# Two stores in the middle of a streaming kernel as a transfer of 120 partitions and one of 8

### What is the reference?

```python
def _L0_conv_ref(x, w1, b1, w2, b2):
    n, c, h, w = x.shape
    xf = x.reshape(n, c, h * w)
    logits = jnp.einsum('ncs,c->ns', xf, w1) + b1
    attn = jax.nn.softmax(logits, axis=-1)
    pooled = jnp.einsum('ncs,ns->nc', xf, attn)
    ctx = jnp.einsum('oc,nc->no', w2, pooled) + b2
    return x + ctx[:, :, None, None]
```

### What was edited?

Stores 42 and 82 (the third group of samples 5 and 10) are issued as two transfers, the first of partitions 0 to 119 and the second of partitions 120 to 127, both on SyncE and both on the slot's semaphore. The count that SyncE waits for takes both in. All else stays.

```diff
+    PARTS = ((0, 120), (120, P))
+
+    def store_in_parts(j):
+        return j in (5 * GROUPS + PER, 10 * GROUPS + PER)
...
     def stores_signalled(j):
-        return DONE * sum(PER if store_in_pieces(i) else 1 for i in range(j % SLOTS, j + 1, SLOTS))
+        return DONE * sum(2 if store_in_pieces(i) or store_in_parts(i) else 1 for i in range(j % SLOTS, j + 1, SLOTS))
...
+                elif store_in_parts(j):
+                    wait_added(n, g * PER + PER - 1)
+                    for lo, hi in PARTS:
+                        sp.dma_start(out_v[lo:hi, n, :, g * GROUP:(g + 1) * GROUP],
+                                     xs[lo:hi, s]).then_inc(slot_stored[s], DONE)
                 else:
                     wait_added(n, g * PER + PER - 1)
                     sp.dma_start(out_v[:, n, :, g * GROUP:(g + 1) * GROUP], xs[:, s]).then_inc(slot_stored[s], DONE)
```

### Where does the old version spend its time?

The page is one execution under the profiler, slowest core; times in us unless marked ns, Lnnn a source line. Parts: engine busy times, 40 slices in busy tenths (PEclk is TensorE's granted clock), DMA queues, the critical chain, the costliest instruction groups (busy, mean ns, idle before and its releaser), DMA issues.

```text
span 1291.0 us, 8284 instructions
## 1 busy us (share of the span) xinstructions
PE 1005.1 (78%) x2204; PEld 443.3 (34%) x2204; DVE 999.8 (77%) x1747; ACT 580.1 (45%) x785; POOL 646.8 (50%) x198
## 2 busy tenths in 40 slices
PE   9989787878778697786887778777788787878740
PEld 5434333324233343333333333332333333333320
DVE  6989887888679777887868787787777877878660
ACT  2355453535435354453544445444353543545441
POOL 0075653908438092470925619175290752908437
PEclk9989898998989989898988989989799887998875
DMA  9989999999999999999999999999999999999969
GB/s 360 419 328 402 426 425 421 426 421 427 424 427 427 427 426 427 428 422 425 427 426 428 426 427 428 426 427 427 428 426 426 427 426 424 416 425 425 425 277 405
DMA packets 76351, 537.69 MB, mean 416 GB/s; under 512 B 5136, under 2 KB 5392, under 8 KB 15888
## 3 DMA queue, kind: packets, MB, share of 16 engines
q1 hardware_dynamic: 75344, 536.89, 99.3%
q10 hardware_dynamic: 960, 0.26, 0.1%
HBM read 268.70 MB, written 268.44 MB: 416 GB/s over the span
## 4 chain that ended last, share of the span: by engine, by line
DMA 52%; DVE 23%; PE 10%; issue 7%; POOL 6%; ACT 1%; SPq 0%; POOLq 0%; DVEq 0%
DMA xs<-in_x_dram 26%; DMA out_dram<-xs 25%; PE logits L203 8%; DVE products L299 8%; DVE exps L299 6%; DVE logits L290 6%; POOL xs L179 6%; DVE xs L333 3%; PE mapped L214 2%; DVE products L314 0%; POOLq L55 0%; ACT exps L243 0%; ACT xs L255 0%; DVE context L326 0%; SPq L134 0%
## 5 line engine op out<-in xcount | busy, mean ns | idle before, releaser
L203 PE MATMUL logits<-xs,neg_w 128*128 128x512 f32 x2048 | 972.2, 635 | 127.5 <-DMA xs<-in_x_dram 127.5
L179 POOL TENSOR_SCALAR xs<-xs,context 128x1024 f32<-128x1024 f32 x192 | 646.2, 3383 | 635.3 <-DVE context L326 635.3
L203 PEld LDWEIGHTS logits<-xs,neg_w 128*128 128x128 f32 x2048 | 411.0, 204 | 675.9 <-issue 490.5
L243 ACT ACTIVATE exps<-logits,neg_max 128x1024 f32<-128x1024 f32 x256 | 285.0, 1113 | 583.3 <-DVE logits L290 583.3
L290 DVE TENSOR_SCALAR_CACHE_REDUCE logits<-logits,neg_b 128x1024 f32<-128x1024 f32 x256 | 329.7, 1288 | 211.8 <-PE logits L203 211.8
L255 ACT ACTIVATE xs<-xs,context 128x1024 f32<-128x1024 f32 x256 | 285.4, 1137 | 99.1 <-DVE context L326 99.1
L299 DVE SCALAR_TENSOR_TENSOR products<-xs,exps 128x1024 f32<-128x1024 f32 x256 | 318.3, 1243 | 0.6
L299 DVE SCALAR_TENSOR_TENSOR exps<-xs,exps 128x1024 f32<-128x1024 f32 x256 | 313.7, 1226 | 0.0
L214 PE MATMUL mapped<-pooled,w2T 128*128 128x1 f32 x128 | 29.4, 351 | 113.2 <-DVE products L314 113.2
L214 PEld LDWEIGHTS mapped<-pooled,w2T 128*128 128x128 f32 x128 | 28.5, 328 | 126.0 <-issue 126.0
L333 DVE TENSOR_SCALAR xs<-xs,context 128x1024 f32<-128x1024 f32 x64 | 70.0, 1154 | 0.6
(11 more groups left out here) (15 smaller groups left out, 13.4 us busy)
## 6 DMA issues: line engine op xcount, KB each, us to landing
out_dram<-xs SPq DMA_DIRECT2D x126, 2048.0 KB, 27.5
xs<-in_x_dram SPq DMA_DIRECT2D x110, 2048.0 KB, 24.5
xs<-in_x_dram SPq DMA_DIRECT2D x35, 1024.0 KB, 23.0
out_dram<-xs SPq DMA_DIRECT2D x4, 1024.0 KB, 4.8
xs<-in_x_dram SPq DMA_DIRECT2D x2, 512.0 KB, 5.0
xs<-in_L_conv_w_dram ACTq DMA_DIRECT2D x1, 256.0 KB, 10.5
neg_w<-in_L_conv_w_dram ACTq DMA_DIRECT2D x1, 1.0 KB, 4.3
neg_b<-in_L_conv_b_dram ACTq DMA_DIRECT2D x1, 0.5 KB, 6.7
```

The lines of the kernel that those rows point to most:

```text
L179: nc.gpsimd.tensor_scalar(resident(n, k, 1), resident(n, k, 1), context[:, n % ROUND, 1:2], None, ALU.add).then_inc(second_half_added, 1)
L203: last = nc.tensor.matmul(logits[:, c % LOGIT_BUFS, b * BANK:(b + 1) * BANK], neg_w1[:, h:h + 1].to_broadcast([P, P]), resident(n, k, h, b ...
L243: nc.scalar.activation(exps[:, c % EXP_BUFS, :], logits[:, c % LOGIT_BUFS, :], ACT.Exp, bias=neg_max[:, n % ROUND, k:k + 1], scale=-1.0, a ...
```

### What were the times without the change?

| what | value |
|---|---|
| time, median of 3 runs | 1290.34 us (1289.5 to 1292.37) |
| the profiled execution's own time | 1292.81 us |
| its span | 1291.0 us |
| bytes over the DMA engines | 537.69 MB, mean 416 GB/s |
| busy share of TensorE (matmul), VectorE, ScalarE, GpSimd | 78%, 77%, 45%, 50% |
| mean granted TensorE clock | 0.893 |

### What was predicted before the run?

The prediction took the kernel as bound by its transfers at 426 to 432 GB/s. It counted 6 of the 8 us lag as gained, less 1.2 us for extra bytes: 4.8 us faster, 1285.5 us, range 1280.5 to 1293.

### What happened to the run time?

The edit hardly moved the run time (+0.32%).

| what | before | after |
|---|---|---|
| time, median of 12 runs | 1292.57 us (1289.5 to 1293.98) | 1295.39 us (1293.4 to 1300.19) |
| ratio after/before | | 1.0032, 95% interval 1.0019 to 1.0044 |
| the profiled execution's own time | 1292.81 us | 1295.21 us |
| its span | 1291.0 us | 1292.6 us |

The kernel became slower by 0.32%, about 4.1 us (0.0032 x 1292.57); the medians alone lie 2.8 us apart. The runs after also spread over 7 us where those before spread over 4.5 us. The two profiled executions differ by less, 2.4 us in time and 1.6 us in span.

A forecast was written before the change was run, and what follows sets the result against it.

The forecast's parts named there:

- The skipped engine is the laggard, its lag is gone: Tail after the last load: the engine both 120-partition transfers skip is the one about 8 us behind; 6 us gained.
- one or two engines end late: Tail: most engines run dry at 1235 to 1240 us, one or two stay busy, about 8 us behind.
- fetches of instructions: Whole kernel: 0.29 MB of instruction fetches may be what put the late engines behind; no separate time given.
- The 120 partitions use 15 engines, the other 8 use eight: Stores 42 and 82: the sixteenth engine skips 4.9 us of work in each, 9.8 us in all.
- The extra bytes cost 1.2 us in all: Stores 42 and 82: the 8 partitions add 16 KB on each of eight engines, 0.6 us a store.
- SyncE's extra issues are hidden: Split stores on SyncE: the extra issues, about 0.5 us each, are hidden by the backlog.
- The way to the other side, engines that collide over a fifth of the two stores: Two split stores: nothing given back, bytes cost 1.2 us, collisions 2 us more, near 1293.5 us; chance of slower 0.19.
- a tail of 38 GB/s: After most engines run dry, 38 GB/s go on to 1245 us and beyond: sign of one or two busy engines.

### Why was the prediction wrong?

The forecast was 4.8 us faster; measured was 4.1 us slower. **The main cause: around a transfer that holds only part of the 128 partitions, packets of the DMA engines take longer.** Where the two split stores run, the rate falls from 427 GB/s to as little as 313 and 364 GB/s, for 15 and 10 us; the lost bytes are worth 3.7 us in the profiled execution. The engines are not idle then (DMA share 0.98 to 1.04). Their 8 KB packets, before all under 330 ns at the first of these places and 309 in the mean, now take in part twice that and more, 365 ns in the mean. The kernel moves 424 to 428 GB/s in nearly every slice, so little is left to make a loss good. Some of it can be: in that execution the loads were 4.3 us late behind the second dip and only 1.5 us at the end.

- *"The skipped engine is the laggard, its lag is gone", worth 6 us.* This is the step that failed. That one or two engines end late was right: of the last load's 16 shares 14 had landed by 1225.0 us, the others at 1227.9 and 1232.6. That the last of them is the one which a 120-partition transfer leaves out was a guess, and a wrong one. With only partitions 0 to 119 stored at the two places the kernel was 2.1 us slower, not 5 us faster, and its last engine still landed the last load 5.1 us behind the one before it (4.7 us before the change). With 14 stores of 120 partitions one engine had 69 us less to do, and the last engine was still 4.4 us behind. The 6 us were also too many: with the last engine's lag gone, the next ends 4.7 us earlier and not 6. Which engine is late, and why, stays open; nothing tested whether fetches of instructions put it behind.
- *The 120 partitions use 15 engines, the other 8 use eight.* Right, by the packets: leaving out the 8 partitions took 17 packets from a store, 16 of data and one for a semaphore; sending 8 partitions once more added 24, 16 of data and eight for the semaphore.
- *The extra bytes cost 1.2 us in all.* Not refuted by itself. With the whole stores kept and only 8 partitions sent a second time the kernel was 2.3 us slower, with an interval of 1.0 to 3.6 us.
- *SyncE's extra issues are hidden.* Right: 14 stores issued as two transfers each, by halves of the channels with all 128 partitions in both, gave 1291.44 us against 1292.95 us.
- *The way to the other side, engines that collide over a fifth of the two stores.* This had the effect right, and its 3.2 us are near the measured 4.1 us; the fifth was a guess, so the nearness is partly luck. It was given too little weight: its 1293.5 us lay even outside the stated range, which ended at 1293. That it is the choice of partitions and not the uneven bytes is shown by 14 stores issued as 64 and 64 partitions: equal bytes on 16 engines, and yet 290 to 306 GB/s at the first of them, where the split by channels, with as many packets, kept 421 to 423.

What exactly makes a packet take twice as long was not isolated: the runs don't tell whether engines meet at the on-chip memory or at DRAM. The Trainium skill, "SBUF — State Buffer", section "Door 1: The DMA port swizzle", says that on-chip memory has 16 ports for transfers, each serving two groups of four partitions 32 apart, and "DMA: Bandwidth & Descriptors", section "The descriptor swizzle", says that in a transfer of 128 partitions every engine stays on a port of its own. That nearly all packets take 309 ns with 128 partitions, and part of them twice that with fewer, fits this; no run here names the port of a packet. Such a port alone doesn't set the cost: of 14 stores of 120 partitions in one execution the first met 132 packets of 330 ns or more, the next eleven 3 to 40 each.

Also open is why the loss grows with repetition. Two split stores cost 4.1 us, 14 cost 76 us; there the first three samples with such a store lost 2.4 to 3.5 us each and every later one 6.1 to 7.3 us. How far the engines are out of step with one another when such a transfer comes may decide, but nothing was run that sets this on its own. The 14 stores of 120 partitions alone took 1297 us in one execution and 1369 us in another, of which no trace was kept, so no cost can be given for them.

### What carries over to other kernels?

In a kernel that runs its transfers at full rate, cut a transfer along positions or channels and keep all 128 partitions in each piece: two pieces by channels cost nothing here (14 stores, ratio 0.9988), pieces of 120 and 8 partitions cost 2 us a store, and 5.5 us when 14 stores had them. Before work is taken off a DMA engine, find out which engine is late; a tail of 38 GB/s says that one is, not which. And look at the GB/s where the DMA share is 1: a full share at a lower rate means that packets take longer, not that the engines have nothing to do.

### What did the runs show of the hardware that was not expected?

- An 8 KB packet takes 309 ns nearly without exception while all transfers hold 128 partitions, and then 600 to 640 ns in part, up to over 900 ns, around a transfer of 120 or of 64 partitions.
- The slow packets go on behind the transfer that starts them: the dip lasts 10 to 15 us, where one store is 4.9 us of work.
- With 14 split stores the loss of each rises from 2.4 us to 6.1 to 7.3 us from the fourth on and stays there; the rate is 409 GB/s in 100 to 200 us and 385 GB/s in 1100 to 1200 us.
- The same kernel with 14 stores of 120 partitions ran in 1297 and in 1369 us.
